# Toeplitz tiles of an SSM convolution: every second partition from DRAM, the odd ones copied on the chip

## Chip, cores and metric

The kernel runs on the 8 cores of one Trainium2 chip. The metric is the device time of one execution in microseconds, that of the slowest core. Times inside a trace count from the first instruction of the core that is looked at.

## What is computed

```python
x = x + L0_ffn(L0_cond(x, L0_cond_weights, itok_B_0_15), ...)      # x: (64, 32, 512)
x = x + L1_ffn(L1_cond(x, log_dt, C, log_A_real, A_imag, D, itok_B_78_3631), w, ...)

# L0_cond: W = weights[condition]; einsum('bct,bcd->bdt', x, W)
# L0_ffn:  silu(x @ gate.T) * (x @ up.T) @ down.T, 512 -> 1792 -> 512
# L1_cond: K = 2 * einsum('hn,hnl->hl', Ct, exp(P)).real           # one kernel of 512 lags per channel
#          y = causal convolution of u with K (by FFT) + u * D, masked by length
# L1_ffn:  x and w quantized to fp8, product 512 -> 512, output quantized to fp8
```

## The kernel before

Each core holds 16 batches and 16 of the 32 output channels: 256 rows of 512 values, as two row tiles (`TILES = 2`) of 128 rows. The work comes in stages. The mixing by condition and the gate, up and down products of the first FFN run in 14 blocks of 128 hidden units (loop over `j`); the weights of block `j` come by a GpSimd DMA, `load_weights(j)`. Beside it VectorE, ScalarE and GpSimd work out the 16 convolution kernels of 512 lags, which TensorE finishes at block 7 (`conv_kernel`).

The second layer's convolution is a matmul with a Toeplitz matrix. Row p of it is the kernel shifted by p lags. The kernels are split in two float16 parts (`PARTS = 2`, loop variable `r`) and in four groups of four channels (`NHS = 4`, loop variable `hs`). SyncE writes both parts to a zero-padded DRAM tensor `kpad` (two DMAs at L337), waits for them (`s_kdr`), and then reads the eight Toeplitz pieces back, one DMA for each `hs` and `r` (L345). Each of these has 128 rows of 4,096 bytes, and row p starts 8 bytes (one lag of four channels) behind row p-1, so that all rows of one piece are read from the same 5 KB of DRAM. Ahead of the second group SyncE waits for the weights of block 12 (L342). All of this is one in-order queue, and behind it wait only the stores of the results.

TensorE's order at the end is written out by hand (L1082 to L1112): the last down products, `turn(0)`, `convolve(0)` for groups 0 and 1, `turn(last)`, a few matmuls that do no work of the result (`warm_up`), `convolve(last)` for groups 2 and 3, then the fp8 products `last_product` and `join_outputs`. `convolve` waits for `s_toep[hs]` (both parts) ahead of the 48 matmuls of each group; the matmuls of one call stand in the profile as L1031, 96 to a call, with output `ps_up` in the first call and `ps_gate` in the second.

Of the kernel before, what the change touches and what calls it, by code (L numbers as in the profile page):

```python
# [12 lines left out]
F16 = mybir.dt.float16  # L13
# [10 lines left out]
P = 128  # L24
# [20 lines left out]
B, CH, T, COND, FF, N_STATE = 64 // BATCH_SPLIT, 32, 512, 16, 1792, 64  # L45
H = 32 // CHAN_SPLIT
KT = T // P
NJ = FF // P
# [7 lines left out]
KPAD = T + P  # L56
PARTS = 2
PART_PAIRS = [(0, 0), (0, 1), (1, 0)]
HS = 4
NHS = H // HS  # L60
# [21 lines left out]
def build_program(nc, x_mix, int_in, cond_w, weights, consts, params, late, w1, out):  # L82
    kpad = nc.dram_tensor("conv_kernel_padded", [PARTS, NHS, KPAD, HS], F16, kind="Internal")

    with ExitStack() as ctx:
        def sb(name, shape, dt=F32):
            return ctx.enter_context(nc.sbuf_tensor(name, shape, dt))
# [4 lines left out]
        def sem(name):  # L92
            return ctx.enter_context(nc.semaphore(name))
# [47 lines left out]
        z = x_in[:, TILES:2 * TILES, :]  # L141
        row_pow_all = x_flat[:, HBUFS * ROWS:HBUFS * ROWS + TILES * P].rearrange("p (a r) -> p a r", a=TILES)
        u = sb("u", [P, PARTS, H, KT, B], F16)
        toep = sb("toep", [P, PARTS, NHS, T, HS], F16)
        mask = sb("mask", [P, KT, B])
        chan_gain = sb("chan_gain", [P, H])

# [54 lines left out]
        s_w = [sem(f"weights_loaded{n}") for n in range(NJ)]  # L202
# [36 lines left out]
        s_kev = sem("kernel_evacuated")  # L239
        s_ksb = sem("kernel_on_chip")  # L240
        s_kdr = sem("kernel_in_dram")
        s_toep = [sem(f"toeplitz_loaded{n}") for n in range(NHS)]
        s_um = sem("unscale_ready")
        s_cg = sem("channel_gain_ready")
# [43 lines left out]
        def half_cols(n):  # L288
            return slice(n * T // 2, (n + 1) * T // 2)
# [37 lines left out]
        @block.sync  # L327
        def _(sp):
            sp.dma_start(ints[:, :], int_in).then_inc(s_int, 16)
            for g in range(0, G, 2):  # L330
                sp.dma_start(x_in[:, g, :], x_mix[g, :, :]).then_inc(s_x[g], 16)
            sp.dma_start(const[:, :], consts).then_inc(s_cst, 16)
            sp.wait_ge(s_zk, 1)
            sp.dma_start(kpad[:, :, T:KPAD, :].rearrange("r g t i -> (r g) (t i)"), zero_k[:, :]).then_inc(s_kdr, 16)
            for r in range(PARTS):
                sp.wait_ge(s_ksb, r + 1)
                sp.dma_start(kpad[r, :, 0:T, :].rearrange("g (a b) i -> a g (b i)", b=L2),  # L337
                             k_parts[:, r, :].rearrange("p (g n) -> p g n", g=NHS)).then_inc(s_kdr, 16)
            sp.wait_ge(s_kdr, 48)
            for hs in range(NHS):  # L340
                if hs == 1:
                    sp.wait_ge(s_w[NJ - 2], 16)  # L342
                for r in range(PARTS):
                    src = bass.AP(tensor=kpad, offset=(r * NHS + hs) * KPAD * HS, ap=[[HS, P], [1, T * HS]])
                    sp.dma_start(toep[:, r, hs, :, :].rearrange("p t i -> p (t i)"), src).then_inc(s_toep[hs], 16)  # L345
            for n in range(2):
                sp.wait_ge(s_fin[0][n], 1)
            sp.dma_start(out[:, 0, :], z[:, 0, :]).then_inc(s_out, 16)
            sp.wait_ge(s_fin[1][0], 1)
            sp.dma_start(out[:, 1, half_cols(0)], z[:, 1, half_cols(0)]).then_inc(s_out, 16)  # L350

            sp.wait_ge(s_out, 16 * 3)
# [592 lines left out]
        def _(pe):  # L945
# [74 lines left out]
            def convolve(tt):  # L1020

                pe.wait_ge(s_u1, 2 * tt + 2)
                for n in range(2):
                    hs = 2 * tt + n
                    pe.wait_ge(s_toep[hs], 16 * PARTS)
                    ps = conv_banks[hs][:, 0:HS * KT * B].rearrange("p (c h b) -> p h c b", h=HS, b=B)
                    for hn in range(HS):
                        h = hs * HS + hn
                        for d in range(KT):
                            for kp, part in PART_PAIRS:  # L1030
                                last = M(ps[:, hn, d:KT, :], toep[:, kp, hs, T - (d + 1) * P:T - d * P, hn],  # L1031
                                         u[:, part, h, 0:KT - d, :],
                                         start=(d == 0 and (kp, part) == PART_PAIRS[0]),
                                         stop=(d == KT - 1 and (kp, part) == PART_PAIRS[-1]))
                    last.then_inc(s_conv, 1)
# [57 lines left out]
            for j in range(TURN_AT, NJ):  # L1093
                down_proj(last, j)
            pe.wait_ge(s_h, NJ)
            convolve(0)
            pe.wait_ge(s_x1, 2)
            turn(last)
            spread_row_powers(last)
            pe.wait_ge(s_pc, 1)  # L1100
            warm_up(conv_banks[2], WARM_CONV)
            convolve(last)
            pe.wait_ge(s_wq, KT)
            last_product(0, (0, 1))
# [82 lines left out]
```

## Time and profile before

| | us |
|---|---|
| time, median of 2 runs (85.77 to 86.37) | 86.07 |
| the profiled execution, its own time | 86.13 |
| its span on the slowest core (core 3) | 84.3 |
| spans of the eight cores | 80.0 to 84.3 |

The span runs from a core's first instruction to its last; the execution's own time is 1.83 us longer than the slowest span. TensorE is busy for 85% of the span, VectorE for 69%, ScalarE for 38%, GpSimd for 36%. The core moves 19.06 MB by DMA, at 226 GB/s on average.

### The profile page before, as it was taken

To read this page: it belongs to the slowest core of one execution; us is meant where nothing else is said; L and a number is where in the kernel's file an instruction comes from. 1 tells how busy PE (TensorE), PEld (TensorE's weight loads), DVE (VectorE), ACT (ScalarE), POOL (GpSimd) and SP (SyncE) were. 2 spreads that over 40 slices of the span, in tenths; PEclk is the share of its full clock that TensorE was granted. 3 is DMA by queue.
4 is the path that set the end of the run, shared out by engine and by line. 5 is a ranking of instruction groups with operands and counts; after the bars stand their busy time and mean duration, and the time that the engine had idled before them with its cause. 6 is when DMAs were issued, how large, how long until landed. Compare 5 with 4: busy or idle time off the path is not lost.

```text
span 84.3 us, 1929 instructions; the slowest of 8 cores (80.0 to 84.3 us)
## 1 busy us (share of the span) xinstructions
PE 72.1 (85%) x715; PEld 63.9 (76%) x715; DVE 58.1 (69%) x190; ACT 31.9 (38%) x83; POOL 30.7 (36%) x61
## 2 busy tenths in 40 slices
PE   5999869949987898999999977999999909999820
PEld 5998859849976787999999865868789709778610
DVE  0598861898997999429898898357596765533770
ACT  0700052372034630598734605644350331227410
POOL 5399110192949814556214134860060500000000
PEclk9999999999999999999999999999999999579999
DMA  0979999999999999999999598979998710000042
GB/s 15 220 100 326 308 313 337 282 303 356 345 358 344 346 308 333 337 341 344 303 336 328 192 93 210 229 115 305 400 146 161 295 54 8 0 0 0 0 153 96
DMA packets 5369, 19.06 MB, mean 226 GB/s; under 512 B 1128, under 2 KB 1520, under 8 KB 5232
## 3 DMA queue, kind: packets, MB, share of 16 engines
q0 software_dynamic: 2448, 12.91, 48.6%
q1 hardware_dynamic: 2192, 5.20, 27.2%
q10 hardware_dynamic: 720, 0.83, 3.7%
q8 instruction: 5, 0.08, 0.4%
q14 instruction: 4, 0.03, 0.1%
HBM read 18.38 MB, written 0.57 MB: 225 GB/s over the span
## 4 chain that ended last, share of the span: by engine, by line
DVE 31%; PE 31%; DMA 13%; issue 11%; ACT 8%; POOL 2%; DVEq 0%; ACTq 0%; POOLq 0%
DMA ffn_weights<-weights 11%; PE acc L978 10%; PE acc L1045 5%; PE ps_gate L1031 4%; PE ps_up L1031 4%; DVE x_in L602 4%; PE ps_misc L1045 3%; DMA cond_in<-cond_w 3%; DVE w_q L816 3%; POOL ffn_weights L362 2%; ACT w_exp L507 2%; DVE w_raw L815 2%; DVE w_exp L809 2%; ACT x_in L464 2%; DVE chan_pow L758 2%
## 5 line engine op out<-in xcount | busy, mean ns | idle before, releaser
L978 PE MATMUL acc<-ffn_weights 128*128 128x512 f32 x56 | 15.7, 402 | 2.1 <-POOL ffn_weights L362 2.1
L362 POOL TENSOR_TENSOR ffn_weights<-x_in,ffn_weights 128x256 fp32r<-128x256 f32 x13 | 11.1, 851 | 17.0 <-ACT ffn_weights L468 17.0
L978 PEld LDWEIGHTS acc<-ffn_weights 128*128 128x128 f32 x56 | 9.5, 188 | 4.6 <-issue 3.4
L468 ACT ACTIVATE ffn_weights<-x_in 128x256 fp32r<-128x256 f32 x14 | 5.8, 413 | 14.4 <-DVE x_in L602 14.4
L964 PEld LDWEIGHTS ps_gate<-y_hi,ffn_weights 128*128 128x128 f32 x56 | 8.3, 188 | 3.6 <-DMA ffn_weights<-weights 2.5
L964 PE MATMUL ps_gate<-y_hi,ffn_weights 128*128 128x256 f32 x56 | 9.2, 286 | 2.1 <-DMA ffn_weights<-weights 2.1
L602 DVE SCALAR_TENSOR_TENSOR x_in<-ps_up,param,x_in 128x256 f32<-128x256 f32 x14 | 6.7, 479 | 5.8 <-ACT x_in L464 5.8
L964 PE MATMUL ps_up<-y_hi,ffn_weights 128*128 128x256 f32 x56 | 9.4, 289 | 0.4 <-DVE x_in L602 0.4
L964 PE MATMUL ps_gate<-y_lo,ffn_weights 128*128 128x256 f32 x56 | 8.8, 279 | 0.0
L964 PE MATMUL ps_up<-y_lo,ffn_weights 128*128 128x256 f32 x56 | 8.8, 279 | 0.0
L964 PEld LDWEIGHTS ps_up<-y_hi,ffn_weights 128*128 128x128 f32 x56 | 7.5, 188 | 1.2 <-DVE x_in L602 1.1
L1003 PE MATMUL ps_gate<-ones 128*128 128x128 bf16 x73 | 7.2, 289 | 1.0 <-POOL ones L414 1.0
L1003 PEld LDWEIGHTS ps_gate<-ones 128*128 128x128 bf16 x73 | 6.9, 137 | 1.0 <-POOL ones L414 1.0
L964 PEld LDWEIGHTS ps_gate<-y_lo,ffn_weights 128*128 128x128 f32 x56 | 7.5, 188 | 0.0
L964 PEld LDWEIGHTS ps_up<-y_lo,ffn_weights 128*128 128x128 f32 x56 | 7.5, 188 | 0.0
L358 POOL DMA_DIRECT2D ffn_weights<-weights x13 | 7.2, 571 | 0.0
L464 ACT ACTIVATE x_in<-ps_gate,param 128x256 f32<-128x256 f32 x14 | 6.4, 458 | 2.0 <-PE ps_gate L964 2.0
L453 POOL TENSOR_TENSOR w_exp<-w_raw,x_in 128x512 f32<-128x512 f32 x2 | 2.6, 1290 | 8.9 <-ACT x_in L547 8.9
L836 DVE TENSOR_SCALAR w_exp<-x_in 128x256 f32<-128x256 f32 x8 | 3.0, 372 | 3.8 <-ACT x_in L563 3.8
L1031 PE MATMUL ps_gate<-u,toep 128*128 128x64 f16 (+3 forms) x96 | 3.5, 189 | 2.1 <-issue 1.9
L1031 PEld LDWEIGHTS ps_gate<-u,toep 128*128 128x128 f16 x96 | 3.4, 118 | 2.3 <-issue 2.0
L507 ACT ACTIVATE w_exp<-w_exp 128x512 f32<-128x512 f32 x4 | 2.5, 632 | 6.3 <-DVE w_exp L809 6.3
(176 smaller groups left out, 127.5 us busy)
## 6 DMA issues: line engine op xcount, KB each, us to landing
ffn_weights<-weights POOLq DMA_DIRECT2D x13, 768.0 KB, 12.6
toep<-conv_kernel_padded SPq DMA_DIRECT2D x8, 512.0 KB, 11.4
w_raw<-w POOLq DMA_DIRECT2D x1, 1024.0 KB, 12.6
late_in<-late POOLq DMA_DIRECT2D x1, 832.0 KB, 10.3
x_in<-x_mix SPq DMA_DIRECT2D x2, 256.0 KB, 5.6
x_in<-x_mix ACTq DMA_DIRECT2D x2, 256.0 KB, 7.6
ffn_weights<-weights POOLq DMA_DIRECT2D x1, 512.0 KB, 8.9
ffn_weights<-weights POOLq DMA_DIRECT2D x1, 256.0 KB, 10.3
```

The source lines that it names most:

```text
L358: pool.dma_start(w_all[:, j, :, :], weights[j, :, :, :]).then_inc(s_w[j], 16)
L362: nc.gpsimd.tensor_tensor(h_lo[:, j, :], act_h[:, j % HBUFS, :], h_hi[:, j, :].bitcast(F32), ALU.subtract).then_inc(s_hlo, 1)
L464: A(act_h[:, j % HBUFS, :], pg[j % 2][:, 0:ROWS], ACT.Silu, scale=gate_sc[:, j:j + 1]).then_inc(s_silu, 1)
L468: A(h_hi[:, j, :], act_h[:, j % HBUFS, :], ACT.Copy).then_inc(s_hhi, 1)
L507: A(w1_exp[:, m, :], w1_exp[:, m, :], ACT.Copy, scale=ROUND_E4M3).then_inc(s_wr, 1)
L602: V.scalar_tensor_tensor(act_h[:, j % HBUFS, :], pu[j % 2][:, 0:ROWS], up_sc[:, j:j + 1], act_h[:, j % HBUFS, :], ALU.mult, ALU.mult).then ...
L836: return V.tensor_scalar(dst, zv, SMALL, -SMALL, ALU.min, ALU.max)
L964: last = M(ps[:, 0:ROWS], w[:, j, k, :], (y_hi, y_lo)[part][:, k, :], start=(part == 0 and k == 0), stop=(part == 1 and k == KT - 1))
L978: last = M(acc[tt][:, :], h[:, j, tile_cols(tt)], down_w[:, j, :], start=(j == 0 and part == 0), stop=(j == NJ - 1 and part == 1))
L1003: M(ps[:, 0:P], ones[:, :], ones[:, :], start=True, stop=True)
L1031: last = M(ps[:, hn, d:KT, :], toep[:, kp, hs, T - (d + 1) * P:T - d * P, hn], u[:, part, h, 0:KT - d, :], start=(d == 0 and (kp, part) == ...
L1045: last = M(last_banks[tt][n][:, 0:T // 2], q[:, c, tile_cols(tt)], w1_q[:, c, half_cols(n)], start=(i == 0 and c == 0), stop=(i == len(par ...
```

## The change

A Toeplitz piece gets one lag more in its row (513 instead of 512). DRAM fills only its 64 even partitions, with 4,104 bytes each. Partition 2m+1 wants the kernel shifted by one lag against partition 2m, which is what partition 2m holds from its second lag on; so one DMA within the chip's memory copies 64 rows of 4,096 bytes from the even partitions to the odd ones. SyncE issues the even loads of groups 0 and 1, and then, for each group, the even load of the group two ahead followed by a wait for the group's own even load and its copy. Sixteen DMAs stand where eight stood, the DRAM bytes of the pieces are halved, and the wait for the weights of block 12 is gone. TensorE waits for two semaphores a group instead of one.

```diff
-        toep = sb("toep", [P, PARTS, NHS, T, HS], F16)
+        toep = sb("toep", [P, PARTS, NHS, T + 1, HS], F16)
...
+        s_teven = [sem(f"toeplitz_even_loaded{n}") for n in range(NHS)]
...
+            def load_even(hs):
+                for r in range(PARTS):
+                    src = bass.AP(tensor=kpad, offset=(r * NHS + hs) * KPAD * HS, ap=[[2 * HS, P // 2], [1, (T + 1) * HS]])
+                    sp.dma_start(toep[0:P:2, r, hs, :, :].rearrange("p t i -> p (t i)"), src).then_inc(s_teven[hs], 16)
+
+            def copy_odd(hs):
+                sp.wait_ge(s_teven[hs], 16 * PARTS)
+                for r in range(PARTS):
+                    sp.dma_start(toep[1:P:2, r, hs, 0:T, :].rearrange("p t i -> p (t i)"),
+                                 toep[0:P:2, r, hs, 1:T + 1, :].rearrange("p t i -> p (t i)")).then_inc(s_toep[hs], 16)
+
+            load_even(0)
+            load_even(1)
             for hs in range(NHS):
-                if hs == 1:
-                    sp.wait_ge(s_w[NJ - 2], 16)
-                for r in range(PARTS):
-                    src = bass.AP(tensor=kpad, offset=(r * NHS + hs) * KPAD * HS, ap=[[HS, P], [1, T * HS]])
-                    sp.dma_start(toep[:, r, hs, :, :].rearrange("p t i -> p (t i)"), src).then_inc(s_toep[hs], 16)
+                if hs + 2 < NHS:
+                    load_even(hs + 2)
+                copy_odd(hs)
...
+                    pe.wait_ge(s_teven[hs], 16 * PARTS)
                     pe.wait_ge(s_toep[hs], 16 * PARTS)
```

## Rows read from the trace of the kernel before

**Rows 1.** Spans and mean granted TensorE clock of cores.

```profile
core 0: 80.0 us, clock 0.979
core 1: 81.7 us, clock 1.000
...
core 3: 84.3 us, clock 0.980
...
core 5: 82.9 us, clock 0.977
```

**Rows 2.** Chain that ended last, core 3, 60 to 74: start, us, what.

```profile
61.79 3.27 PE ps_up L1031 x96
...
66.60 0.84 PE ps_gate L1031 x20
67.43 1.93 issue
69.37 2.69 PE ps_gate L1031 x76
```

**Rows 3.** Timeline of TensorE, cores 1 and 5: start, us, instructions, [idle before].

```profile
68.38 2.67 PE L1031 MATMUL ps_gate<-u,toep 128*128 128x32 f16 x76 [0.93 <-issue]
...
68.90 3.11 PE L1031 MATMUL ps_gate<-u,toep 128*128 128x32 f16 x76 [1.49 <-issue]
```

**Rows 4.** The same of core 0.

```profile
65.74 3.47 PE L1031 MATMUL ps_gate<-u,toep 128*128 128x64 f16 x96 [0.15 <-DVE u L901]
```

**Rows 5.** Stretches, core 3: us, busy by engine, granted clock, DMA share, GB/s.

```profile
72.00:74.00 2.00, 2.00 (x13) 1.38 (x11) 1.16 (x4) 0.42 (x1) 0.00 (x0) 0.50 0.00 0
74.00:76.00 2.00, 2.00 (x15) 1.60 (x14) 0.73 (x3) 0.47 (x1) 0.00 (x0) 0.74 0.00 0
```

**Rows 6.** DMA queues: cores 0 (64.15:64.25), 1 (65.9:66), 5 (66.4:66.5), 3 (66.9:67).

```profile
q8 instruction: 1, 0.02, 58.8%
...
q8 instruction: 1, 0.02, 58.9%
...
q8 instruction: 1, 0.02, 57.8%
...
q8 instruction: 1, 0.02, 58.6%
```

**Rows 7.** Toeplitz issues: core 3 all and third; core 5 third; core 0 all.

```profile
L345 SPq DMA_DIRECT2D toep<-conv_kernel_padded x8: 343/582/1479, 47.4 to 52.5; - x8
DMA to landing us min/median/max: 6.1/11.4/16.9
...
L345 SPq DMA_DIRECT2D toep<-conv_kernel_padded x1: 602/602/602, 48.5 to 48.5; - x1
DMA to landing us min/median/max: 10.5/10.5/10.5
...
L345 SPq DMA_DIRECT2D toep<-conv_kernel_padded x1: 2134/2134/2134, 48.8 to 48.8; - x1
DMA to landing us min/median/max: 11.0/11.0/11.0
...
L345 SPq DMA_DIRECT2D toep<-conv_kernel_padded x8: 342/772/1190, 46.2 to 51.9; - x8
DMA to landing us min/median/max: 5.1/9.6/13.5
```

**Rows 8.** SyncE's queue, core 3, 48:51, 58:61, 47.5:68.3: packets, MB, share of 16 engines.

```profile
q1 hardware_dynamic: 57, 0.23, 86.6%
...
q1 hardware_dynamic: 317, 1.16, 99.6%
...
q1 hardware_dynamic: 1151, 4.19, 88.3%
```

**Rows 9.** DMA issues of the page: KB, us to landing.

```profile
out_rows<-x_in SPq DMA_DIRECT2D x1, 256.0 KB, 2.0
```

## The prediction

> **What bounds the kernel now.** I read the spans of the cores first [rows 1]. The metric is the slowest core, and core 3 (84.3 us) is 4.3 us longer than core 0 (80.0): whatever makes that difference is worth more than anything that all cores share. Next the chain of core 3 over its last third [rows 2]. It runs through TensorE: the first convolution (61.79, 96 matmuls in 3.27 us), then the second from 66.60, which stops after 20 of its 96 matmuls for 1.93 us. The kernel has a wait ahead of matmul 1 and ahead of matmul 49 and none at 21, so this is no semaphore of the program; the chain calls it "issue", time in which the engine waited for nothing that the profile shows. Cores 1 and 5 stop too, with the same 76 matmuls left, for 0.93 and 1.49 us [rows 3]; core 0 runs its 96 in one piece [rows 4].
>
> The view of the DMA queues tells what is late. The instruction queue q8 moves one block of 0.02 MB (instructions, 16 KB), shown at 64.2 on core 0, 65.9 on core 1, 66.4 on core 5 and 66.9 on core 3 [rows 6]. TensorE's matmuls resume at 68.38, 68.90 and 69.37 [rows 2, 3], which is 2.5 us after the block's start each time (2.4 to 2.5 as these windows round). On core 0 the same 2.5 us end at 66.7, where its 20th matmul would be done (65.74 + 0.84 = 66.58): the block comes with no slack at all even there. Core 3 is 0.86 behind core 0 (66.60 against 65.74), so its block was due at about 65.0, and it started 1.9 later. The stop is a late fetch of TensorE's program, and each microsecond of lateness is one of idle TensorE.
>
> Beside what does it come late? The Toeplitz pieces still stream. On core 3 the last one lands at 52.5 + 16.9 = 69.4, on core 0 at 51.9 + 13.5 = 65.4 [rows 7]. The stream is not steady: on core 3 it moves 317 packets in 3 us between 58 and 61 (16 engines x 3 us x 99.6% / 317 = 0.151 us a packet) but 57 packets in the 3 us from 48 (0.73 us each) [rows 8]. Over all, 1,024 rows take 16 x 20.8 x 88.3% / 1,024 = 0.287 us each. So the reads of the same few KB of DRAM are often slow, and the full-rate floor of 0.151 is a little over half the mean.
>
> A sum over cores checks this reading. Core 0 needs 80.0 - 65.74 = 14.26 us from the start of the second convolution to the end. Core 1 starts it at 68.38 - 0.93 - 0.84 = 66.61: 66.61 + 14.26 + 0.93 = 81.8, shown 81.7. Core 3: 66.60 + 14.26 + 1.93 = 82.8, shown 84.3; the missing 1.5 is the granted clock behind the stop, 0.50 (the lower level, 1.2 GHz) in 72 to 74 and 0.74 in 74 to 76, which gives 2 x 0.50 + 2 x 0.26 = 1.5 us of lost work [rows 5]. So without the stop the odd cores would end at 66.60 + 14.26 = 80.86. That is 3.4 us under the span and the whole prize.
>
> The Trainium skill, page "Runtime: NRT & Kernel Launch", section "Instruction fetch mechanics", says that instructions come in 16 KiB blocks and that crossing a block is "mostly hidden". The size agrees with q8's 0.02 MB; by the second half the stop would have no cause here and a shorter stream would bring nothing, but the 1.93 us on core 3 show the fetch in the open, and I go by the row.
>
> **The change part by part.**
>
> Even loads: 512 rows instead of 1,024 from DRAM, 4,104 bytes instead of 4,096 (0.2%, nothing). The first six issues, three groups, carry 384 rows, as the first three of the old issues did. The third old one landed at 48.5 + 10.5 = 59.0 on core 3 and 48.8 + 11.0 = 59.8 on core 5 [rows 7]; I take these for the landing of even group 2. All the cores still read in this phase, so I give it no relief.
>
> Copies: no row shows a copy within the chip's memory. The nearest is the store of results, 256 KB from there in 2.0 us from issue to landing [rows 9], and a stream that writes there at 0.151 us a packet when DRAM is quick [rows 8]. Lower bound: 0.151 a row, 128 x 0.151 / 16 = 1.2 us a group; no row has a faster packet of this size. Upper bound: twice that, 2.4 us, if reading and writing the same memory, or two DMA engines at the same entrance, halve the rate. I take 1.2, because both nearest rows run at that rate one way.
>
> The new order, core 5 (the latest): even groups 0 to 2 by 59.8; copy 0, issued when even 0 has landed (at some 53, so it stands in the queue in time), by 61.0; even group 3, 128 rows at 0.151 to 0.287, +1.2 to 2.3, by 62.2 to 63.3; copy 1 by 63.4 to 64.5; copies 2 and 3 by 65.8 to 66.9. On core 3 all is 0.8 earlier.
>
> TensorE wants group 0 at 61.7, group 1 half a call later at 63.4 (61.79 + 3.27/2), group 2 at 66.6 and group 3 at 68.3. So group 0 is in time by 0.7, groups 2 and 3 are in time, and group 1, which now stands behind all of even group 2 and 3, is 0 to 1.1 late on core 5 and 0 to 0.3 on core 3. Everything behind `convolve(0)` on TensorE (the second transpose, and ScalarE and VectorE that wait for it) moves by it one for one. I take 0.6.
>
> The fetch: the stream now ends at 66 to 67 by landing instead of 69.4 on core 3, its last packets about a microsecond ahead of that, at about the moment when the block is due (65.0). Before, lateness was 1.9 where the stream had 4.4 us to go to its last landing (65.0 to 69.4), and none where it had 1.2 (64.2 to 65.4, core 0). With 1 to 2 left, 0 to 0.5; I take 0.3. A stop of 0.93 left core 1 at its full clock, so no clock is lost.
>
> The rest: the dropped wait for block 12 was no wait (the third issue follows the first two, 0.34 and some 0.6 us, at 48.5); its cover is that the weights are in by then, and if they were not, the even loads would share the engines with them. Sixteen issues at about 0.6 us hold nobody on SyncE: behind its new waits stand only its own later loads and the stores of the results. The issues before the first wait take some 4 us, and each copy's wait is over while the queue still holds rows of the load issued after it. The new waits of TensorE are for semaphores that the copy's own implies, so they cost an instruction each, four in all, bounded by 0 and by the 0.05 us of the chain's short issue steps: nothing to 0.2, taken as 0. They hide nowhere, but a block of instructions begins three instructions earlier by them, no more.
>
> Sum: 80.86 + 0.6 + 0.3 = 81.8 on the slowest core; with 1.83 around the span, **83.6 us**, 2.9% under the median (the profiled execution's 86.13 is 0.06 over it).
>
> **The rivals.**
>
> *Half-rate copies, and the first convolution waits.* A copy takes 2.4 us a group. Core 5: copy 0 at 62.2 (0.5 late), even 3 at 64.5, copy 1 at 66.9 against 62.2 + 1.65 = 63.9: 3.0 more. The second convolution starts 3.5 late, the stream still runs when the block is due (68.5 against 71.7), so the stop comes back with 1.2, and some clock with 0.6. Span 80.86 + 3.5 + 1.2 + 0.6 = 86.2, time **88.0**: slower. It decides from about 0.25 us a copied row on: there stops and waits reach the 3.4 us that were to be won. For it: a copy reads and writes the same memory, in rows of 64 partitions, and no row shows one. Against it: SyncE's stream at 0.151 is at one direction's full rate with 128 partitions.
>
> *The gain is eaten in between.* Copies at about 0.2 us a row: group 1 is 1.6 late on core 5, the fetch 0.8, the clock falls a little (0.4). Span 83.7, time **85.5**: no change. For it: the maximum over eight cores picks the worst of every term, and the order of issue puts group 1, which had 2 us of room, behind 256 rows of later groups.
>
> *The change does what it says in full.* DRAM reads are spread by 16 bytes instead of 8 and half as many, both delays go: 80.86 + 1.83 = **82.7**. Against it: core 5's 59.8.
>
> **How the numbers follow.** Forecast 0.40, half-rate copies 0.22, eaten 0.27, in full 0.11. The forecast's own range, by its bounds (0 to 1.1 and 0 to 0.5), is 82.7 to 84.3. The range reaches from the full gain, 82.5, to the half-rate copies, 88.0, and leaves out the worse half of these. About 2% is what a measurement of this kernel tells from no change, 84.3 to 87.8. Faster: 0.11 + 0.36 of the forecast's 0.40 = 0.47. Slower: 0.18 of the 0.22. Same: the rest, 0.35.
>
> **What the changed profile would show.** Right: the last copy lands by 67 on every core; the 96 matmuls of the second convolution in one piece or with a gap under 0.6; q8's block within 0.5 of the end of the first convolution; granted clock 1.00 after 70; copies of 128 rows in 1.2 to 1.5 us of the queue. Wrong: a gap inside `ps_up` L1031 at its 49th matmul that a Toeplitz copy ends, over 1 us; packets of SyncE's queue above 0.25 us between 58 and 66; a stop after some 18 matmuls of the second call as long as before, although the stream has ended, which would take the stream out of the cause.

## The result, and the profile after

The changed kernel takes 83.23 us in the median of 11 runs (82.69 to 83.96), the kernel before 86.33 us in 10 runs on the same chip (85.02 to 88.42). The ratio is 0.970, with an interval of 0.963 to 0.977: faster. All ratios leave out the executions that one die slowed or that lie over 1.5% above their kernel's fastest, so they lie nearer to 1 than the medians do (83.23 / 86.33 = 0.964). The profiled execution of the changed kernel took 82.71 us.

The cores come first, each with its span and mean granted TensorE clock. The slowest span was 84.3 [rows 1] and is 80.6, and all eight now lie between 79.9 and 80.6:

```profile
core 2: 80.6 us, clock 1.000
core 3: 80.6 us, clock 1.000
core 4: 79.9 us, clock 0.992
```

The chain that ended last on core 3, 60 to 74 us (start, us, what). Where 20 matmuls, 1.93 us of "issue" and 76 matmuls stood [rows 2], the second convolution is one piece:

```profile
61.46 3.31 PE ps_up L1045 x96
...
66.31 3.40 PE ps_gate L1045 x96
69.70 1.33 PE acc L1059 x12
```

It starts at 66.31, and 66.31 + 14.26 us, core 0's time to the end before, is 80.57: the span is nothing but the start of this convolution and the work behind it. The stretches of core 3 whose granted clock was 0.50 and 0.74 [rows 5] (us, busy by engine, granted clock, DMA share, GB/s):

```profile
72.00:74.00 2.00, 2.00 (x21) 1.71 (x19) 1.05 (x5) 1.51 (x4) 0.00 (x0) 1.00 0.00 0
74.00:76.00 2.00, 1.96 (x18) 1.50 (x16) 1.52 (x5) 0.91 (x3) 0.00 (x0) 1.00 0.00 0
```

The DMA queues of core 3 in 62.3 to 62.4. The block of instructions that started at 66.9 [rows 6] starts here at 62.36:

```profile
q8 instruction: 1, 0.02, 82.6%
```

The Toeplitz DMAs: on core 3 all eight even loads, then all eight copies; on core 5 the last even load of group 2, issued at 50.3, and the two copies of group 1, issued at 55.0 and 55.6. They answer to [rows 7].

```profile
L345 SPq DMA_DIRECT2D toep<-conv_kernel_padded x8: 508/582/621, 46.3 to 53.1; - x8
DMA to landing us min/median/max: 3.2/5.2/6.6
...
L350 SPq DMA_DIRECT2D toep<-toep x8: 465/580/597, 51.3 to 59.4; - x8
DMA to landing us min/median/max: 2.8/4.9/5.8
...
L345 SPq DMA_DIRECT2D toep<-conv_kernel_padded x1: 581/581/581, 50.3 to 50.3; - x1
DMA to landing us min/median/max: 5.8/5.8/5.8
...
L350 SPq DMA_DIRECT2D toep<-toep x2: 579/580/581, 55.0 to 55.6; - x2
DMA to landing us min/median/max: 4.5/4.6/4.7
```

Even group 2 is whole on core 5 at 50.3 + 5.8 = 56.1. Group 1 is whole at 55.6 + 4.7 = 60.3 and is wanted at 62.7 (the first convolution starts there at 61.0, and its second half 1.7 later). On core 2, whose stream ends last, the final copies land by 63.7.

SyncE's queue on core 3 in 48 to 51, 58 to 61 and 47.5 to 62.3 (packets, MB, share of 16 engines), against [rows 8]:

```profile
q1 hardware_dynamic: 228, 0.76, 87.5%
...
q1 hardware_dynamic: 367, 1.20, 98.3%
...
q1 hardware_dynamic: 1280, 4.20, 90.0%
```

The early stretch, all DRAM reads, moves 0.76 MB where it moved 0.23, and the middle one, mostly copies, 1.20 MB where the quickest stretch of before moved 1.16. The stream is over at 62.3 instead of 68.7.

The early stretch must not be read as quicker DRAM. Core 3 was the slowest reader of before; core 0 moved 0.71 MB in its 48 to 51 before and 0.53 after. In the packet records a 4 KB row from DRAM takes 0.23 to 0.29 us before and 0.23 to 0.27 after (means of the cores). What is quicker is the other half of the rows: a copied row takes 0.16 us on every core.

### The profile page after: what moved, and what is told of

Read it like the earlier page. It is cut to its first block, busy times and chain, and to the rows that moved or that the text cites. A ratio compares the mean times of both kernels' runs of the same rounds, so it can differ in the third digit from the quotient of the medians.

```text
span 80.6 us, 1940 instructions; the slowest of 8 cores (79.9 to 80.6 us)
## 1 busy us (share of the span) xinstructions
PE 70.5 (87%) x715; PEld 63.0 (78%) x715; DVE 58.0 (72%) x190; ACT 31.9 (40%) x83; POOL 30.7 (38%) x61
## 4 chain that ended last, share of the span: by engine, by line
PE 34%; DVE 32%; DMA 9%; ACT 9%; issue 9%; POOL 2%; ACTq 1%; DVEq 0%; POOLq 0%
PE acc L991 10%; DMA x_in<-x_mix 9%; PE ps_gate L1045 4%; PE ps_up L1045 4%; DVE x_in L615 4%; PE acc L1059 3%; PE ps_misc L1059 3%; DVE w_q L829 3%; POOL ffn_weights L375 2%; ACT w_exp L520 2%; PE acc L968 2%; PE ps_gate L977 2%; DVE w_raw L828 2%; PE ps_misc L968 2%; DVE w_exp L822 2%
## 5 line engine op out<-in xcount | busy, mean ns | idle before, releaser
L375 POOL TENSOR_TENSOR ffn_weights<-x_in,ffn_weights 128x256 fp32r<-128x256 f32 x13 | 11.1, 851 | 17.0 <-ACT ffn_weights L481 17.0
L829 DVE SCALAR_TENSOR_TENSOR w_q<-w_exp,w_raw 128x512 bf16<-128x512 f32 x4 | 4.4, 1108 | 0.1
L828 DVE SCALAR_TENSOR_TENSOR w_raw<-w_exp,w_raw 128x512 f32<-128x512 f32 x4 | 2.8, 693 | 1.2 <-ACT w_exp L520 1.2
## 6 DMA issues: line engine op xcount, KB each, us to landing
w_raw<-w POOLq DMA_DIRECT2D x1, 1024.0 KB, 12.1
```

Source lines behind the costliest of these rows:

```text
L375: nc.gpsimd.tensor_tensor(h_lo[:, j, :], act_h[:, j % HBUFS, :], h_hi[:, j, :].bitcast(F32), ALU.subtract).then_inc(s_hlo, 1)
L828: step(V.scalar_tensor_tensor(w, e, FP8_MIN_NORMAL * ROUND_E4M3, w, ALU.max, ALU.subtract))
L829: V.scalar_tensor_tensor(w1_q[:, m, :], e, FP8_MIN_NORMAL * ROUND_E4M3, w, ALU.max, ALU.subtract).then_inc(s_wq, 1)
```

## Experiments

Ten kernels ran, two of them twice, in three sets of four. The kernel before ran beside each set and took 84.77, 86.17 and 84.75 us (medians), so ratios are compared rather than times, and kernels of one set first. Wherever a block of instructions is called late here, the measure is this: where nothing stands in its way the block starts 0.95 us after the start of the first convolution (core 3 after: 61.40 and 62.36; five other cores 0.95 to 1.1); "late" is what it comes behind that. The queue moves other blocks too: TensorE's is taken to be the one that starts 2.2 to 2.5 us ahead of the resuming matmul, and where nothing stops, the first behind the convolution's start.

**A tail of small copies** (set 1). The changed kernel, with eight more copies of 64 rows behind the last one.

```diff
                 copy_odd(hs)
+            sp.wait_ge(s_up, NJ)
+            for k in range(8):
+                dead = w_all[(k + 1) % 2:P:2, k // 2 * 2:k // 2 * 2 + 2, 1, :]
+                sp.dma_start(dead.bitcast(F32), toep[0:P:2, k % 2, 0, 1:T + 1, :]...).then_inc(s_tail, 16)
```

> The changed kernel with eight more copies within the chip's memory (64 rows of 4,096 bytes each, into weights that are no longer needed) queued on SyncE behind the last Toeplitz copy. The pieces land as in the changed kernel; only the stream goes on, 8 x 0.64 = 5.1 us longer, to about 67 to 68.5. Theory A (the block of TensorE's instructions waits behind SyncE's stream): the block starts at 65.5 to 67.5 instead of 62.0 to 62.6, the second convolution stops after about 18 matmuls for 0.9 to 2.8 us, time 84.5 to 87.5. Rival B (the block is late because DRAM is busy with the Toeplitz reads): DRAM is idle here, so the block starts at 62.5, no stop, time 83.2 within 0.6.

Measured: 82.45 us, ratio 0.980 (0.971 to 0.990). The queue is busy to between 67.5 and 70.5, the block is 0.3 to 1.7 late, and no core stops. So a stream that is still running when the block is asked for does not by itself bring the stop back. The prediction's picture, lateness that grows with what the stream has left, needed more than that.

**Odd rows from DRAM too** (set 1, and again in set 3 with more executions). The order of the changed kernel without its copies.

```diff
-                    sp.dma_start(toep[1:P:2, r, hs, 0:T, :]..., toep[0:P:2, r, hs, 1:T + 1, :]...)
+                    src = bass.AP(tensor=kpad, offset=(r * NHS + hs) * KPAD * HS + HS, ap=[[2 * HS, P // 2], [1, T * HS]])
+                    sp.dma_start(toep[1:P:2, r, hs, 0:T, :]..., src)
```

> The changed kernel with one part undone: the odd partitions come from DRAM too, by DMAs of the same 64 rows in the same order behind the same waits. Theory A with slow reads of the same few KB: 1,024 DRAM rows again, the stream ends at 65 to 68.5, stops of 1 to 2 us inside the second convolution on some cores, time 85.3 to 87. Rival C (smaller DMAs, their order or the dropped wait made the gain): the stream ends by 63.5 and the time is 83.2 within 0.6.

> The odd rows read from DRAM too, in the order of the changed kernel; all else as changed. Theory (the gain has two parts: no stop, which the order with its earlier groups already brings here, and group 1 in time, which only the copies bring): 0.5 to 2% slower than the changed kernel of the same call, no stop in the second convolution, first convolution waits 0.3 to 2 us for group 1 on some cores. Rival (the order alone is the whole gain): the same time as the changed kernel within 0.5%.

Measured: 83.42 us, ratio 0.989 (0.974 to 1.004), and 83.55 us, ratio 0.987 (0.976 to 0.998); the unaltered changed kernel in set 3 had 0.986 (0.979 to 0.993). The medians of set 3 are 0.7 us apart, but the intervals overlap, so the times alone don't separate the two. The traces do show a difference. The second convolution hardly stops (0.09 us at most): the block is 0.6 to 2.1 late in the first run and 0.9 to 2.6 in the second, close to what will turn out to be the limit. Instead the first convolution waits at its second half. TensorE's timeline on core 6 and on core 2 (start, us, instructions, [idle before]), then two stretches of core 2:

```profile
63.99 1.80 PE L1045 MATMUL ps_up<-u,toep 128*128 128x64 f16 x48 [1.12 <-DMA toep<-conv_kernel_padded]
...
63.35 1.86 PE L1045 MATMUL ps_up<-u,toep 128*128 128x64 f16 x48 [0.76 <-DMA toep<-conv_kernel_padded]
...
65.00:67.00 2.00, 2.00 (x19) 1.93 (x17) 0.81 (x3) 1.04 (x3) 0.02 (x1) 0.50 0.29 117
67.00:69.00 2.00, 2.00 (x47) 2.00 (x45) 2.00 (x7) 0.43 (x1) 1.26 (x1) 0.76 0.04 8
```

This is the wait that the prediction priced at 0.6 us for group 1, with the copies turned back into reads; core 2 pays once more by a granted clock of 0.50, and ends at 81.9. No core of the changed kernel has such a wait. So the new order, with DMAs of half the rows, takes most of the stop, and the copies keep group 1 in time. A count of 4 KB rows says a little more. When the block was asked for, 254 to 280 rows had not started on the four cores of the kernel before that stop, and 210 to 271 of them went ahead of the block; on its other four cores 124 to 212 had not started. With the odd rows from DRAM 92 to 244 had not started, and only 44 to 175 went ahead. Why fewer go ahead in this order was not tried.

**Rows from an address each** (set 1). The kernel before, but each of the 128 rows of a piece is read from its own 4 KB of a DRAM tensor of zeros, written early; the convolution's result is left out.

```diff
-                    src = bass.AP(tensor=kpad, offset=(r * NHS + hs) * KPAD * HS, ap=[[HS, P], [1, T * HS]])
-                    sp.dma_start(toep[:, r, hs, :, :]..., src)
+                    sp.dma_start(toep[:, r, hs, :, :]..., apart[:, :])
```

> The kernel before, but each row of a Toeplitz piece is read from an address of its own: 512 KB of zeros in DRAM, filled at the beginning, read eight times as 128 rows of 4,096 bytes. The Toeplitz matrix is zero, so the convolution's result is left out; all instructions stay. Theory A with slow reads of the same few KB: packets near 0.16 us, the stream ends at 59 to 61, no stop, time 82.8 to 83.8, without any copy on the chip. Rival D (reads are slow because eight cores read at once, whatever the address): mean packet 0.23 us or more, the stream ends at 65 to 68, stops as before, time 85.5 to 87.

Measured: 83.9 us, ratio 0.997 (0.989 to 1.005). All the old DRAM bytes in the old order, and no stop on any core. SyncE's queue on core 3 over its stream, 49.7 to 63.5, and the second convolution there:

```profile
q1 hardware_dynamic: 1152, 4.19, 92.2%
...
67.76 3.36 PE L1034 MATMUL ps_gate<-u,toep 128*128 128x64 f16 x96 [0.15 <-DVE u L904]
```

The 1,024 rows cost 16 x 13.8 x 92.2% / 1,024 = 0.199 us each, against 0.287 [rows 8]. So it is where the rows lie that makes the reads slow, and not DRAM as such; the likely reason is that a whole piece lies in the same 5 KB. The new rows also begin at multiples of 4 KB, which was not varied by itself, but 60 to 79% of the old rows took 0.17 us or less, so the place where a row begins does not slow every read. The time gains nothing that can be told, as the first convolution starts later, probably for the filling of the zeros: on core 3 at 62.89 instead of 61.73, on the median core by 0.8 us. So this run tells about the stop, not about a better kernel.

**Instructions added ahead** (set 1), **and taken away** (set 2). The kernel before, with 32 waits more on TensorE, or with 16 warm-up matmuls fewer at the start (32 instructions with their weight loads).

```diff
+                    if count == WARM_START and n < 32:
+                        pe.wait_ge(s_one, 1)
...
-        WARM_START, WARM_CONV = 61, 12
+        WARM_START, WARM_CONV = 45, 12
```

> The kernel before with 32 more instructions on TensorE (waits that are already over, among the warm-up matmuls at the start), as many as 16 matmuls with their weight loads take. Theory A (the stop is the end of a block of instructions): the stop stands after 4 of the 96 matmuls of the second convolution instead of 20, on the cores whose stream is late, and is about 0.5 us longer, time 86 to 87.5. Rival E (a Toeplitz piece or another datum is awaited at the 21st matmul): the stop stays after 20.

> The kernel before with 16 warm-up matmuls less at the start (45 instead of 61), that is 32 instructions less on TensorE. Theory A2: a block of instructions ends 16 matmuls later, so on the cores with a late stream the stop of the second convolution stands after 36 of its 96 matmuls instead of 20, and is about 0.55 us shorter. Rival E (a Toeplitz piece or other datum is awaited at the 21st matmul): the stop stays after 20.

Measured: the first took 86.44 us, one run. Its 32 equal waits became a single instruction in the program (60 waits of TensorE in the trace instead of 59), so next to nothing was shifted, and it says little: TensorE stops after the 20th matmul again, but on cores 1, 3, 4 and 7 (2.13, 1.56, 0.79 and 0.25 us), where the profiled run of before had it on 1, 3, 5 and 7. The second took 85.97 us, one run. Core 4 of it, TensorE's timeline, and its instruction queue in 67.1 to 67.25:

```profile
66.10 1.36 PE L1031 MATMUL ps_gate<-u,toep 128*128 128x64 f16 x36 [0.15 <-DVE u L901]
69.57 2.14 PE L1031 MATMUL ps_gate<-u,toep 128*128 128x64 f16 x60 [2.10 <-issue]
...
q8 instruction: 1, 0.02, 40.5%
```

With 16 matmuls fewer at the start of the program the stop comes exactly 16 matmuls later, after 36 instead of 20, on both cores that stop (core 0 for 0.59 us). It belongs to a place in the program, not to a buffer, a wait or a moment of the stream. A count agrees: 1,211 instructions of TensorE stand in the trace ahead of the resuming matmul on every stopped core of the kernel before, of this one and of the slow tail below, and 1,212 with the one wait more. As a block of instructions starts 2.2 to 2.5 us ahead of each resumption, the stop is the end of the block before it.

**A deep tail of copies** (set 2). Four copies of 512 KB behind the last copy of the changed kernel, issued one behind the other, to test whether depth was missing in the small tail.

```diff
+            for k in range(4):
+                src = toep[:, k % 2, 0, 0:T, :].rearrange("p t i -> p (t i)").bitcast(F32)
+                sp.dma_start(dead[k], src).then_inc(s_tail, 16)
```

> The changed kernel with four copies within the chip's memory of 512 KB each (all 128 partitions, 4,096 bytes a row, into memory no longer needed) queued on SyncE behind the last Toeplitz copy. They are all issued by about 62, and with 5.2 us of work the stream ends at 67 to 68.5. In every trace so far the block of instructions was due for loading about 0.95 us after the first convolution's start (62.2). Theory A2 (the block waits for what SyncE has issued ahead of it, from DRAM or not; eight small copies issued one by one never stood deep enough): it starts at 65 to 67.5, the second convolution stops after about 18 matmuls for 0.5 to 3 us, time 1 to 4.5 us over the changed kernel's. Rival B (slow DRAM reads hold it up): DRAM is idle, the block starts at 62 to 63, no stop, time within 0.6 of the changed kernel's.

Measured: 82.93 us, ratio 0.967 (0.960 to 0.975). The queue is busy to between 68.4 and 70.9. The block is 0.7 to 1.8 late and TensorE doesn't stop; on core 5 it starts at 64.35, still 1.75 late (SyncE's queue in 62.3 to 69.2, the instruction queue in 64.3 to 64.45, and the second convolution):

```profile
q1 hardware_dynamic: 884, 2.27, 85.7%
...
q8 instruction: 1, 0.02, 38.2%
...
66.56 3.37 PE L1056 MATMUL ps_gate<-u,toep 128*128 128x64 f16 x96 [0.15 <-DVE u L925]
```

Two megabytes queued for the engines cost the block under 2 us. It doesn't wait for the queue to empty.

**Every fourth partition from DRAM** (set 2). One row in four is read, and three copies fill the others.

```diff
+                src = bass.AP(tensor=kpad, offset=hs * KPAD * HS, ap=[[4 * HS, P // 4], [NHS * KPAD * HS, PARTS], [1, (T + 3) * HS]])
...
+                for m in range(1, 4):
+                    sp.dma_start(toep[m:P:4, :, hs, 0:T, :]..., toep[0:P:4, :, hs, m:T + m, :]...)
```

> The changed kernel taken further: DRAM fills every fourth partition with three lags more, and three copies of 32 rows and both parts fill the others. 256 DRAM rows instead of 512. Theory A2: the stream ends at 59.5 to 61.5 instead of 62.1 to 63.3, the block of instructions starts when it is asked for (62.2), there is no stop left to remove, so the time is the changed kernel's within 0.6. Rival F (the stream's end itself is still worth time): 0.8 us or more under the changed kernel. Rival G (copies of 32 rows run at half rate): group 1 comes late into the first convolution, 1 to 3 us slower.

> The changed kernel unaltered, as a measure beside the others on this chip: 0.97 of the kernel before if the first comparison holds here, 0.98 to 1.0 if the kernel before stops less on this chip.

Measured: 83.17 us, ratio 0.971 (0.960 to 0.982), and the unaltered changed kernel in the same set 83.62 us, 0.974 (0.966 to 0.982). Halving the DRAM reads once more brings nothing in time that can be told: its stream ends at 61.3 to 63.3 and the changed kernel's beside it at 62.9 to 65.6, but TensorE waits for neither.

**A tail of slow reads, and the old wait** (set 3). To the changed kernel four loads of 512 KB were added, as the deep tail, but read from the same few KB of DRAM as the Toeplitz rows. Another kernel of the set puts the wait for weight block 12 back.

```diff
+            for k in range(4):
+                src = bass.AP(tensor=kpad, offset=k * KPAD * HS, ap=[[HS, P], [1, T * HS]])
+                sp.dma_start(dead[k].bitcast(F16), src).then_inc(s_tail, 16)
...
+            sp.wait_ge(s_w[NJ - 2], 16)
             load_even(1)
```

> The changed kernel with four more loads of 512 KB behind its last copy: rows of 4 KB read again from the same few KB of DRAM as the Toeplitz rows, into memory that is no longer used; nothing of the computation is left out. Theory H (the block of instructions waits behind the rows already queued on its DMA engine, and it is the slow reads of the same few KB that make this wait longer than the 2.28 us of slack): packets behind the copies above 0.25 us in the mean, the block 2.3 to 4.6 us late on several cores, TensorE stops after the 20th matmul of the second convolution there for 0.3 to 2.3 us, time 1 to 4% over the changed kernel (84.0 to 86.5). Rival B (DRAM reads of the other cores, not the queue): the same, if their reads slow the block itself. Rival D (only the arrangement of the loads before counts): the block at most 1.8 late as behind the on-chip copies, no stop, time as the changed kernel (82.5 to 83.9).

> The changed kernel with the old wait for weight block 12 put back ahead of the second group of even loads. If the dropped wait was no wait (prediction): same time as the changed kernel within 1%, first loads at the same times within 0.5 us. If it paced the loads: the second group is issued 1 us or more later and group 1 lands that much later, still ahead of its need at about 63; time up to 0.5% longer.

> The changed kernel unaltered, as the measure for the other three of this call: 83.0 to 83.9, 2.5 to 3.5% under the kernel before; both convolutions in one piece.

Measured, the slow reads: 88.76 us (85.66 to 89.6), against 82.84 for the changed kernel in the same set (82.48 to 83.0): slower, and by more than was expected. The stops pull its cores apart by 4.0 to 7.4 us, on other cores from run to run, so no ratio is given; the two ranges do not meet. Core 5: TensorE's timeline, the block of instructions in 69.2 to 69.35, SyncE's queue in 62.3 to 69.2, one stretch behind the stop, and the spans of two cores:

```profile
66.23 0.80 PE L1057 MATMUL ps_gate<-u,toep 128*128 128x64 f16 x19 [0.15 <-DVE u L926]
71.57 3.20 PE L1057 MATMUL ps_gate<-u,toep 128*128 128x32 f16 x77 [4.55 <-issue]
...
q8 instruction: 1, 0.02, 37.8%
...
q1 hardware_dynamic: 308, 1.10, 83.8%
...
71.00:73.00 2.00, 1.43 (x36) 1.43 (x36) 0.05 (x1) 0.00 (x0) 0.00 (x0) 0.50 0.49 167
...
core 5: 86.7 us, clock 0.961
core 6: 80.1 us, clock 1.000
```

The stop is back, on six of eight cores, on three of them for 3.7 us or more. It stands after 19 matmuls, as the changed kernel has three waits more ahead of that place. A packet of the queue takes 16 x 6.9 x 83.8% / 308 = 0.300 us here. The deep tail of copies had the same bytes and moved 2.27 MB in the same stretch against 1.10. Its depth was not quite the same: when the block was asked for, three of its four loads at most were issued, and here all four on the cores that stop. On core 6 of the deep tail, where the first load was issued 2.2 us before that as it was here, the block was 1.6 late and nothing stopped. So the source makes most of the difference. With all the stops side by side the arithmetic of the stop closes:

| kernel, core | block starts | late | stop | late less stop |
|---|---|---|---|---|
| before, 1 | 65.93 | 3.25 | 0.93 | 2.3 |
| before, 5 | 66.45 | 3.79 | 1.49 | 2.3 |
| before, 3 | 66.92 | 4.24 | 1.93 | 2.3 |
| before, 0 | 64.19 | 2.39 | none | - |
| slow tail, 1 | 65.15 | 3.53 | 1.24 | 2.3 |
| slow tail, 3 | 66.12 | 4.61 | 2.08 | 2.5 |
| slow tail, 5 | 69.27 | 7.00 | 4.55 | 2.45 |
| slow tail, 6 | 62.09 | 0.05 | none | - |
| deep tail of copies, 1 | 63.86 | 1.81 | none | - |

The stopped cores that the table leaves out (7 of before; 0, 2 and 4 of the slow tail) give 2.4 to 2.5. About 2.3 to 2.5 us of lateness are free, and each microsecond more is a microsecond of stop. On cores 6 and 7 of the slow tail the block came on time although the same loads stood in the queue. There the first slow load had been issued 1.3 and 1.1 us before the block was asked for, and 6 and 18 rows of the copies had not started. On the six cores that stop it was issued 2.1 us before or more, and every row of the copies had started. So it matters how far the slow loads have come. Three points stay open: by what rule rows go ahead of a block, and how many; whether the queue alone holds it up or the other cores' reads of DRAM do so too; and whether slow reads of distinct rows would do the same in this place. The kernel before with an address for each row had reads from DRAM ahead of the block (0 to 1.5 late) and no stop.

The old wait: 82.54 us, ratio 0.984 (0.975 to 0.992), against 0.986 (0.979 to 0.993) without it. The second group's loads are issued as soon behind the first group's with it (0.62 to 0.64 us) as without (0.62 to 0.82). It was no wait.

## Why the prediction was right, and where its terms were off

The forecast was 83.6 us and faster; the kernel takes 83.23. Its cause held, two of the terms of its sum did not, and that the sum came so near is in part luck.

- **The stop is a late block of instructions.** Shown, twice: it moves with the program by exactly the 16 matmuls taken away, and it comes back, on six cores, when slow reads are put where the block is asked for. The 1.93 us of core 3 and the 1.5 us of clock behind them are both gone, as the term of 80.86 for the odd cores said; core 3 measured 80.6.
- **"Its block was due at about 65.0, and it started 1.9 later."** The stop's size was right and the account behind it was not. 65.0 is when TensorE needs the block to start; it is asked for at about 62.7, by the 0.95 us above. So it came 4.2 late, of which 2.3 were free. The sign that the prediction named, a block within 0.5 us of the end of the first convolution (64.77 on core 3), was not seen for the same reason: it starts at 62.36. The prediction tied lateness to how much of the stream was left at 65.0, and took 0.3 us on from there. Within the kernel before there is such a link, by the rows that had not started when the block was asked for. As a rule the tails refute it: a stream that runs to 67.5 or beyond costs nothing if it is of on-chip copies, and 4.55 us if it is of slow reads. In the changed kernel at most 55 rows are left then, all copies, the block is 0 to 0.94 late, and the 0.3 measured 0.
- **Group 1, "0 to 1.1 late; I take 0.6".** It measured 0: landed at 60.3 on core 5 where 63.4 to 64.5 was expected. The step that failed is the one ahead of it, "All the cores still read in this phase, so I give it no relief": even group 2 was whole on core 5 at 56.1 and not at 59.8. That is no relief for all cores. From the first issue on, the first 384 rows took 8.9 to 12.1 us on the eight cores before, 12.1 on core 5, and 9.1 to 10.5 after. The 59.8 that the prediction went by was the slowest core's, and none of the changed kernel's trace is as slow (9.5 to 11.1 us in a second one). Whether the change evens the cores out is not shown, as a row from DRAM takes about as long as before. The price that was meant is real: with the odd rows from DRAM group 1 came 0.75 to 1.12 us late on the worst cores, though even group 2 was as early as here (55.1 to 57.2).
- **Copies at 1.2 us a group.** Near: a copied row takes 0.16 us and a group 1.28, on 64 partitions as on 128. The 0.151 of the prediction had counted the small packets of the queue as rows. The rival of half-rate copies isn't seen in any run here. By the Trainium skill, page "SBUF — State Buffer", section "Door 1: The DMA port swizzle", the rate depends on how many of the 16 ports the partitions reach, and every second partition reaches all of them. The copies' 0.16 us a row agrees.
- **The stream's end**, 66 to 67 by landing: too late by some 3 us, as it was built on the same 59.8; it was 62.5 to 63.7.
- **The dropped wait** was put at nothing, and the run with it back agrees.

The sum was 81.8 for the slowest core. Without the two terms it is 80.86 + 1.83 = 82.7, the rival in which the change does what it says in full, which had a chance of 0.11; its quicker reads did not come. The profiled execution took 82.71, as 80.6 in span and 2.1 around it. Most of the other half microsecond of the median is the slowest of eight cores in other executions (81.0 and 81.1 in span in the two at the median, up to 81.5). For that the prediction had no term, and the 0.9 us of its two failed terms stood in its place: that 83.6 lies as near to 83.23 as it does is luck. Of the 3.4 us of the prize 3.1 came in the medians (86.33 - 83.23), as at most 55 rows, all copies, were left in the queue when the block was asked for. That the slow reads had to be gone for this is not shown: with the odd rows from DRAM they were still there, and TensorE stopped for 0.09 us at most.

The sentence that crossing a block of instructions is "mostly hidden" (the Trainium skill, "Runtime: NRT & Kernel Launch", section "Instruction fetch mechanics") describes the changed kernel, where the block is up to 0.94 us late and costs nothing. The kernel before, with 0.93 to 1.93 us of stop on three cores shown [rows 2, 3], is its exception, and the tail of slow reads makes 4.55 us of it.

## What to carry to other kernels

Where TensorE idles inside a run of matmuls with no wait of the program, look at when the block of its instruction queue starts, and compare with a core that did not stop. What to clear out of its way is slow reads more than traffic as such: of many rows that overlap in the same few KB of DRAM, read a part and copy the rest on the chip. Look at all cores before taking a price from one: the slowest reader of one trace was not there in the next. Lateness is measured from the request and not from the need, since the slack between the two is what comes free.

## What the runs showed of the hardware

- Rows of 4 KB read from the same 5 KB of DRAM cost 0.23 to 0.29 us each in the mean over a core's stream, half as many of them 0.23 to 0.27, the old number of rows from an address each 0.19 to 0.20, and the commonest packet 0.159.
- Copies between every second partition and its neighbour ran at that commonest rate, 0.16 us a row, in rows of 4 KB on 64 partitions.
- A block of instructions came at most 1.8 us late behind 2 MB of queued copies, and 0.05 to 7.0 us late behind 2 MB of queued slow reads.
- The granted clock fell to 0.50 after a stop of 1.93 us (core 3 before) and stayed at full after 0.93 (core 1 before). After waits of 0.76 and 1.12 us in the first convolution, with the odd rows from DRAM, it fell on core 2 and not on core 6. So the length of one idle stretch alone doesn't tell whether it falls.
